# A vision block's FFN1 and q, k, V projections as three float32r products of split halves

### What does this kernel compute?

```python
h = tok(x) ; h = concat(cls_tok, h)                  # 64 x 197 x 256
# attention, 16 heads of 16, on layernorm(h)
q = silu(x @ Wq.T); k = silu(x @ Wk.T); v = silu(x @ Wv.T)
q_dir = q / (norm(q) + EPS); k_dir = k / (norm(k) + EPS)
scores = (q_dir . k_dir) * (norm(q) * q_scale) * (norm(k) * k_scale)
probs = softmax(where(causal, scores, -inf))
h = h + (probs @ v) @ Wo.T
# feed-forward, on layernorm(h)
y = square(relu(x @ W_fc.T)) @ W_proj.T              # 256 -> 1024 -> 256
# five steps: mem = 0.9 mem + y - (mem > 1); spike = mem > 1
h = h + sum(spikes) / 5
```

### What does the change do?

Each activation and weight of FFN1, q, k and V is held as two float32r tiles, an upper half (the value rounded to float32r) and a lower half (value minus upper half). A product becomes upper x upper + upper x lower + lower x upper, in one PSUM bank. ScalarE's copy out of the bank now writes the upper half, and a new VectorE step, `back1_rest` or `back2_rest`, writes the lower one and frees the bank. The weights are split once, on VectorE (q, k, V) and GpSimd (FFN1). To make room, SiLU is written over the tanh, the squares have two buffers instead of four with the norm product cut in four steps, the norm path shares a buffer with SiLU of V, and the spike count shares one with the ReLU. All places in the order are new.

```diff
-    "recip": (-10.787,),
-    "gate": (-4.150,),
-    "g_mm": (-9.005, -8.217, -8.002, -6.192),
+    "recip": (-9.753,),
+    "gate": (-7.957,),
+    "g_mm": (-9.372, -9.329, -8.167, -7.158),
...
-    "v_mm": (-9.148, -7.270, -5.306, -1.574),
-    "silu_v": (-8.737, -5.610, -1.744, 0.425),
+    "v_mm": (-11.056, -5.934, -4.868, -2.108),
+    "silu_v": (-9.039, -5.145, -0.988, 0.064),
...
-        "back1": ("D", [("back1_mm", m, "back1_out", m) for m in range(2)]),
+        "back1": ("D", [("back1_mm", m, "back1_rest", m) for m in range(2)]),
-        "back2": ("D", [("back2_mm", m, "back2_out", m) for m in range(2)]),
+        "back2": ("D", [("back2_mm", m, "back2_rest", m) for m in range(2)]),
...
-        r2, nwr, rinv = (th[0:2 * HEADS, j, :] for j in range(3))
-        v2 = sb("v2", [P, 4, D])
+        vflat = sb("vflat", [P, 3 * T2 + 2])
+        v2 = vflat[:, 0:4 * D].rearrange("p (t d) -> p t d", t=4)
+        r2, nwr, rinv = (vflat[0:2 * HEADS, j * T2:(j + 1) * T2] for j in range(3))
-        cn = sb("cn", [P, DC, T2])
+        cn = rr
...
 def qk(p, b, c):
+                y = psum_of("qk", c, p)[:, 0:T2]
                 for k in range(DC):
-                    mm = pe.matmul(psum_of("qk", c, p)[:, 0:T2], wqk[:, k, c * P:(c + 1) * P], lnT[:, k, :],
-                                   start=(k == 0), stop=(k == DC - 1))
+                    upper, lower = wqkH[:, k, c * P:(c + 1) * P], wqkL[:, k, c * P:(c + 1) * P]
+                    pe.matmul(y, upper, lnH[:, k, :], start=(k == 0), stop=False)
+                    pe.matmul(y, upper, lnL[:, k, :], start=False, stop=False)
+                    mm = pe.matmul(y, lower, lnH[:, k, :], start=False, stop=(k == DC - 1))
...
 def ffn1(p, b, f):
+                    upper, lower = wfcH[:, k, f * P:(f + 1) * P], wfcL[:, k, f * P:(f + 1) * P]
+                    pe.matmul(y, upper, l2H[:, k, :], start=(k == 0), stop=False)
+                    pe.matmul(y, upper, l2L[:, k, :], start=False, stop=False)
+                    mm = pe.matmul(y, lower, l2H[:, k, :], start=False, stop=(k == DC - 1))
...
 def v(p, b, t):
+                    upper, lower = lnH[:, k, n0:n0 + r], lnL[:, k, n0:n0 + r]
+                    pe.matmul(y, upper, wvH[:, k, :], start=(k == 0), stop=False)
+                    pe.matmul(y, upper, wvL[:, k, :], start=False, stop=False)
+                    mm = pe.matmul(y, lower, wvH[:, k, :], start=False, stop=(k == DC - 1))
...
+            def norm(p, b, c):
+                pe.wait_ge(s_sq, 4 * p + c + 1)
+                if c == 0:
+                    wait_free(pe, "norm", 0, p)
+                mm = pe.matmul(psum_of("norm", 0, p)[0:2 * HEADS, 0:T2], hrows[:, c, :], sq[:, c % 2, :], start=(c == 0), stop=(c == 3))
...
 def silu_v(p, b, t):
+                if t == 0:
+                    dve.wait_ge(s_rn, 12 * (p + 1))
...
+            def split_proj(p, b, part):
+                if p > 0:
+                    return
+                upper, lower, whole = ((wqkH, wqkL, wqkf), (wvH, wvL, wvf))[part]
+                dve.wait_ge(s_wp, 16 * len(projections))
+                dve.tensor_copy(upper[:, :, :], whole).then_inc(s_psplit, 1)
+                dve.wait_ge(s_psplit, 2 * part + 1)
+                dve.tensor_tensor(lower[:, :, :], whole, upper[:, :, :], ALU.subtract).then_inc(s_psplit, 1)
+
+            def back1_rest(p, b, m):
+                dve.wait_ge(s_ln, 2 * p + m + 1)
+                dve.tensor_tensor(lnL[:, m, :], psum_of("back1", m, p)[:, 0:T2], lnH[:, m, :],
+                                  ALU.subtract).then_inc(free_of("back1", m, p), 1)
+
+            def back2_rest(p, b, m):
+                dve.wait_ge(s_l2, 2 * p + m + 1)
+                dve.tensor_tensor(l2L[:, m, :], psum_of("back2", m, p)[:, 0:T2], l2H[:, m, :],
+                                  ALU.subtract).then_inc(free_of("back2", m, p), 1)
```

More of the change, by code:

```diff
@@ L97 @@
 STEPS_AT = {
[L98 to L115, removed]
-    "recip": (-10.787,),
-    "gate": (-4.150,),
-    "g_mm": (-9.005, -8.217, -8.002, -6.192),
-    "q_hat": (-8.590, -7.689, -7.434, -5.912),
-    "part0_q": (-8.092, -5.805, -2.468, -1.612),
-    "rest_q": (-6.103, -2.792, -2.434, -1.953),
@@ L122 @@
-    "part1_q": (-5.779, -2.219, -0.993, 0.032),
-    "part2_q": (-3.764, -2.159, 4.501, 5.216),
-    "restack": (-15.501, -13.578, -10.220, -9.824, -5.988, -5.623, -5.216, -2.057, 0.329, 0.526, 1.185, 6.568),
-    "v_mm": (-9.148, -7.270, -5.306, -1.574),
-    "tanh_v": (-8.406, -6.155, -4.088, 0.681),
-    "silu_v": (-8.737, -5.610, -1.744, 0.425),
-    "part0_v": (-7.435, -4.262, -0.735, 4.639),
-    "rest_v": (-0.575, 9.731, 11.737, 12.933),
-    "part1_v": (-1.210, 11.581, 13.834, 17.996),
@@ L131 @@
[L131 to L143, removed]
[3 rows of a table removed]
-    "exp": (21.600, 23.728, 24.734, 25.762, 27.785, 28.197, 30.473, 31.757, 32.535, 32.748, 34.748, 35.146,
[12 rows of a table removed]
[L160 to L175, removed]
@@ L176 @@
-    "spikes": (83.631, 83.938, 84.435, 84.712, 85.101, 87.673, 89.572, 89.768, 90.119, 90.308, 90.524, 92.252),
-    "store": (107.645,),
+    "load_x": (-53.622,),
+    "embed_mm": (-35.650, -35.058, -34.041, -32.815, -31.458, -30.874),
+    "embed_out": (-32.100, -29.990),
+    "turn1_mm": (-29.124, -28.666),
+    "turn1_out": (-28.484, -28.092),
+    "stats1": (-28.598, -27.827),
+    "rstd1": (-27.461,),
+    "apply1": (-24.369, -24.009, -23.433, -23.331),
+    "back1_mm": (-23.993, -23.379),
@@ new lines @@
+    "back1_out": (-22.899, -22.672),
+    "back1_rest": (-22.685, -22.316),
+    "split_proj": (-43.583, -33.963),
+    "qk_mm": (-21.578, -20.639, -19.964, -18.909),
+    "tanh_qk": (-20.976, -20.889, -19.539, -18.381),
+    "silu_qk": (-21.356, -20.693, -18.530, -18.015),
+    "square": (-20.332, -19.970, -17.908, -17.172),
+    "norm_mm": (-19.516, -18.134, -17.503, -17.165),
+    "split_w": (-0.023, 7.100),
+    "norm_out": (-16.921,),
+    "over_norm": (-17.481, -16.865, -15.191, -14.746, -14.573, -14.267, -14.205, -13.075, -12.042, -11.824,
+        -11.652),
@@ new lines @@
+    "recip": (-9.753,),
+    "gate": (-7.957,),
+    "g_mm": (-9.372, -9.329, -8.167, -7.158),
+    "q_hat": (-8.860, -8.310, -7.152, -5.943),
+    "part0_q": (-8.437, -7.912, -6.656, -2.076),
+    "rest_q": (-7.681, -3.704, -3.222, -1.738),
+    "part1_q": (-7.503, -3.078, -1.784, 0.101),
+    "part2_q": (-5.834, -3.213, 3.054, 3.557),
+    "restack": (-14.395, -14.142, -13.450, -11.788, -10.374, -9.508, -9.182, -8.427, -8.234, -8.041, -6.683,
+        -5.835),
+    "v_mm": (-11.056, -5.934, -4.868, -2.108),
@@ new lines @@
+    "tanh_v": (-10.233, -5.234, -3.258, -1.543),
+    "silu_v": (-9.039, -5.145, -0.988, 0.064),
+    "part0_v": (-5.866, 0.055, 0.697, 6.532),
+    "rest_v": (-6.259, 2.108, 10.059, 13.288),
+    "part1_v": (-1.494, 11.002, 13.040, 18.343),
+    "part2_v": (10.891, 12.217, 13.295, 23.882),
+    "score": (4.797, 5.118, 5.236, 6.554, 6.572, 6.915, 6.960, 7.835, 8.844, 10.062, 11.411, 11.660, 13.342,
+        13.755, 14.520, 15.034, 15.726, 16.572, 16.925, 17.982, 19.403, 21.858, 22.549, 24.359, 24.954,
+        26.068, 28.579, 28.826, 31.805, 32.478, 32.565, 33.935),
@@ new lines @@
+    "smax": (4.987, 5.778, 5.890, 7.048, 7.515, 7.846, 8.471, 9.185, 9.831, 10.628, 11.887, 12.158, 13.736,
+        14.207, 14.580, 14.771, 16.479, 16.966, 17.198, 18.414, 19.852, 22.988, 24.111, 24.553, 26.211,
+        28.557, 31.710, 32.010, 32.626, 33.753, 33.922, 33.953),
+    "max_mm": (15.844, 34.945),
+    "max1": (16.580, 35.495),
+    "max_rest": (16.490, 35.240),
+    "max2": (18.227, 35.988),
+    "max3": (18.931, 36.238),
+    "max_rows": (-0.094, 27.879),
[3 rows of a table added]
+    "exp": (21.605, 23.064, 23.620, 24.510, 26.838, 27.562, 30.099, 31.406, 32.394, 32.488, 34.272, 34.459,
[12 rows of a table added]
@@ new lines @@
+    "o_div": (29.616, 29.964, 42.837, 44.485, 45.329, 52.737, 54.992, 56.225),
+    "ot_mm": (50.485, 56.419),
+    "ot_out": (54.649, 55.667),
+    "wo_mm": (58.076, 59.087),
+    "residual": (59.191, 59.330),
+    "turn2_mm": (60.171, 60.396),
+    "turn2_out": (59.478, 61.613),
+    "stats2": (61.150, 61.175),
+    "rstd2": (58.736,),
+    "apply2": (64.869, 65.140, 65.385, 65.787),
+    "back2_mm": (66.370, 66.628),
+    "back2_out": (66.660, 66.814),
+    "back2_rest": (66.781, 67.118),
+    "ffn1_mm": (68.198, 68.711, 69.679, 70.612, 70.869, 71.771, 76.024, 78.087),
@@ L178 @@
+    "relu": (68.617, 70.281, 72.092, 72.993, 73.057, 74.512, 76.456, 79.754),
+    "square_relu": (69.538, 69.995, 70.123, 72.806, 74.629, 75.283, 77.227, 80.787),
+    "ffn2_mm": (79.569, 80.833, 82.062, 82.100, 84.715, 84.807, 85.781, 87.112),
+    "spikes": (83.094, 83.243, 83.685, 85.243, 85.613, 87.436, 88.501, 89.014, 90.116, 90.485, 90.896, 91.143),
+    "store": (85.572,),
 }
@@ L251, in program @@
         clsT = sb("clsT", [P, DC])
-        wqk = sb("wqk", [P, DC, 2 * D])
-        wv = sb("wv", [P, DC, D])
+        wqkH = sb("wqkH", [P, DC, 2 * D], F32R)
```

(126 more changed lines are left out.)

### What does the profiler show before the change?

The page is one execution under the profiler, slowest core; times in us unless marked ns, Lnnn a source line. Parts: engine busy times, 40 slices in busy tenths (PEclk is TensorE's granted clock), DMA queues, the critical chain, the costliest instruction groups (busy, mean ns, idle before and its releaser), DMA issues.

```text
span 2283.1 us, 52137 instructions
## 1 busy us (share of the span) xinstructions
PE 2133.2 (93%) x17024; PEld 1397.4 (61%) x17024; DVE 1787.6 (78%) x7228; ACT 1468.9 (64%) x4001; POOL 1109.3 (49%) x2372
## 2 busy tenths in 40 slices
PE   4689999999999999999999999999999999999886
PEld 2456666666666666666666666666666666666554
DVE  4477888878888887888887788888788888878863
ACT  2367666667666667766666776666776666677652
POOL 2344545455454555544555545454554545555421
PEclk7779999999999999999999999999999999999998
DMA  3222221122222112222112222211222221121100
GB/s 122 65 65 65 73 73 45 40 62 73 72 73 65 35 50 71 72 73 73 47 38 62 73 73 73 71 35 51 63 73 73 73 66 33 51 71 51 51 9 15
DMA packets 73468, 138.03 MB, mean 60 GB/s; under 512 B 14064, under 2 KB 64240, under 8 KB 68848
## 3 DMA queue, kind: packets, MB, share of 16 engines
q1 hardware_dynamic: 73200, 134.69, 20.0%
HBM read 43.07 MB, written 12.91 MB: 25 GB/s over the span
## 4 chain that ended last, share of the span: by engine, by line
PE 69%; DVE 16%; ACT 5%; DMA 4%; issue 3%; POOL 2%; SPq 0%; ACTq 0%; DVEq 0%
PE bankD L571 14%; PE bankD L582 10%; PE bankD L423 9%; PE bankD L465 8%; PE bankD L562 4%; DMA kst<-part 4%; DVE th L773 4%; DVE cn L840 3%; PE bankT L523 3%; PE bankD L473 3%; PE bankT L521 3%; PE bankS L500 3%; DVE p L807 2%; ACT bankT L694 2%; PE bankD L433 2%
## 5 line engine op out<-in xcount | busy, mean ns | idle before, releaser
L691 ACT ACTIVATE p<-bankT 128x266 f16<-128x266 f32 x1024 | 398.9, 390 | 462.2 <-PE bankT L523 342.9
L807 DVE TENSOR_TENSOR p<-bankT,p 128x266 f16<-128x266 f32 x1024 | 429.9, 428 | 143.5 <-ACT bankT L694 135.2
L796 DVE CUSTOM_DVE_ANT_0 bankS<-bankS,rowmask 128x197 f32<-128x197 f32 x1024 | 409.1, 400 | 0.0
L694 ACT ACTIVATE bankT<-bankT 128x266 f32<-128x266 f32 x1024 | 384.1, 384 | 0.0
L582 PE MATMUL bankD<-hs,wproj 128*128 128x394 f32 x1024 | 381.4, 500 | 0.0
L571 PE MATMUL bankD<-l2T,wfc 128*128 128x394 f32 x1024 | 379.2, 503 | 0.8 <-issue 0.8
L792 DVE CUSTOM_DVE_ANT_0 bankS<-bankS,rowmask 69x69 f32<-69x69 f32 x1024 | 236.7, 231 | 169.9 <-PE bankS L500 169.7
L934 POOL TENSOR_TENSOR hs<-rr 128x394 f32<-128x394 f32 x256 | 214.8, 844 | 250.8 <-ACT rr L707 250.0
L423 PE MATMUL bankD<-x_sb,wtok 128*128 128x392 f32 x768 | 289.6, 503 | 8.1 <-DMA btok<-b_tok 8.1
L523 PE MATMUL bankT<-keymask,eyeb 128*128 128x197 bf16 x1024 | 255.4, 252 | 0.0
L521 PE MATMUL bankT<-qst,kst 99*128 99x197 bf16 x1024 | 253.8, 250 | 0.0
(11 more groups left out here) (109 smaller groups left out, 5551.5 us busy)
## 6 DMA issues: line engine op xcount, KB each, us to landing
qst<-part SPq DMA_DIRECT2D x192, 197.0 KB, 3.4
kst<-part SPq DMA_DIRECT2D x192, 197.0 KB, 3.1
x_sb<-x_t SPq DMA_DIRECT2D x32, 1176.0 KB, 5.7
out_t<-cn SPq DMA_DIRECT2D x32, 394.0 KB, 2.9
qst<-mp SPq DMA_DIRECT2D x192, 6.2 KB, 1.9
wfc<-w_fc SPq DMA_DIRECT2D x1, 1024.0 KB, 7.1
wproj<-w_proj SPq DMA_DIRECT2D x1, 1024.0 KB, 9.1
wtok<-w_tok SPq DMA_DIRECT2D x1, 768.0 KB, 4.2
```

The source lines that it names most:

```text
L691: act.activation(p1[:, n % 2, 0:PCOLS], psum_of("st", n, p)[:, 0:PCOLS], ACT.Exp)
L694: act.activation(psum_of("st", n, p)[:, 0:PCOLS], psum_of("st", n, p)[:, 0:PCOLS], ACT.Exp).then_inc(s_p1, 1)
L796: dve.tensor_tensor_reduce(out=tail, in0=tail, in1=rowmask[:, TAIL:PCOLS], scale=1.0, scalar=2 * NEG, op0=ALU.add, op1=ALU.max, accum_out= ...
L807: dve.tensor_tensor(p2[:, n % 2, 0:PCOLS], psum_of("st", n, p)[:, 0:PCOLS], p1[:, n % 2, 0:PCOLS], ALU.subtract).then_inc(free_of("st", n, ...
```

### How long did it take before?

| | |
|---|---|
| median of 3 runs | 2285.57 us (2282.22 to 2286.5) |
| the profiled execution | 2285.05 us |
| its span | 2283.1 us |
| TensorE products busy | 2133.2 us (93%) |
| TensorE weight loads busy | 1397.4 us (61%) |
| VectorE busy | 1787.6 us (78%) |
| ScalarE busy | 1468.9 us (64%) |
| GpSimd busy | 1109.3 us (49%) |
| mean granted TensorE clock | 0.973 of full speed |

### Did it help?

New time over old: 0.9705, so faster.

| | before | after |
|---|---|---|
| median | 2285.24 us (4 runs) | 2217.45 us (4 runs, 2216.1 to 2218.46) |
| ratio to before | 1 | 0.9705 (95% interval 0.9688 to 0.9722) |
| span of the profiled execution | 2283.1 us | 2214.3 us |
| TensorE busy, and the rest of the span | 2133.2 and 149.9 us | 2033.3 and 181.0 us |
| VectorE busy | 1787.6 us | 1844.5 us |

The kernel is about 68 us faster. TensorE is busy for 99.9 us less and out of work for 31.1 us more; the two make up the 68.8 us of the span.

A forecast was written before the change was run, and what follows sets the result against it. The prediction took TensorE, 93% busy, to bound the kernel, with VectorE second. It summed 2286 - 108 (cheaper products) + 42 (norm path and fuller VectorE) to 2220 us, range 2160 to 2275.

The forecast's parts named there:

- cheaper products: On TensorE, float32r products for FFN1, q, k (88 us) and V (about 19 us) were to shed about 108 us.
- four subtractions for each pair: On VectorE, four added steps of about 561 ns per pair, 72 us together, making its waits show more on TensorE.
- the new order and buffers: Narrowed norm path and shared buffer, priced together with the fuller VectorE at 1.3 us a pair, about 42 us.
- The price of a chunk: On TensorE, an FFN1, q or k chunk was to take 1.11 us in place of 1.34, 0.23 us less.
- everything shed would come out: The sum took TensorE's whole 108 us of shed work off the kernel's time.
- The strongest way to the other side: TensorE's three float32r weight loads per product do not hide; kernel ends at about 2315 us; chance of slower 0.17.
- The order and the norm path: Reciprocal 0.38 slots ahead of the first gate product, 1.78 before; SiLU of V waits for the gate; within 42 us.

### Why the prediction came out right, and where its steps missed

The main cause of the gain is the cheaper products. With float32 products put back into the changed kernel, everything else kept, it took 2296.28 us in place of 2217.45 us, 1.0040 and 0.9705 of the kernel before. The forecast of 2220 us was 2.6 us off, but that closeness is luck: one of its two terms was too large by about as much as the other was wrong.

| term | predicted | measured |
|---|---|---|
| cheaper products | -108 us | -67 us without the VectorE subtractions, -77 us with them |
| four subtractions for each pair | part of +42 us | +26 us |
| the new order and buffers | part of +42 us | -26 us |
| sum | -66 us | -67 us (-26 - 67 + 26) |

The measured sum takes the order and buffers first, then the products, then the subtractions. What the new products bring in the old order was not run.

**The products.** The prediction priced a chunk of three float32r products at 0.23 us less than its float32 form, all of them at 108 us, and took all of it as bound. The price of a chunk held: from the start of the bf16 product ahead of it to the next start behind it, the median of a chunk that stands alone is 1.21 us, and 1.44 us with float32 products in the same order. The step that was mis-sized is that everything shed would come out. When only the products changed, TensorE's busy time fell by 96 us with the subtractions in place, and 81 us of the span came out; without the subtractions it fell by 90 us, and 69 us came out. TensorE's own waits grew by 15 and 20 us. Why its busy time fell by less than the 108 us of the price stays open. The page "FP8 and Floating Point Precision" of the Trainium skill, in TensorE Precision Notes, says that a true float32 product goes through the array in four passes. An estimate from that figure, taking one pass for a float32r product, puts three of them at three quarters of one float32 product. The trace is near this estimate for chunks in a row, where 1.08 of 1.34 us is 0.81.

**The weight loads.** The strongest way to the other side was that three loads for each product would not hide. They do: products of 394 columns follow each other at 0.18 us, and those of a V chunk of 128 tokens, with 256 columns, at 0.12 us, with a load of about 190 ns for each. The 2315 us named for that case do not follow from its terms either: half of 72 us on top of 2286 us is 2322 us.

**The subtractions.** They take 564 ns each, as forecast from a step of 561 ns, and put 67 us on VectorE. Removing them alone, with the number of products kept, brought 26 us (2192.82 us), with TensorE's busy time unchanged. In the trace TensorE waits for them for 18.9 us at the q and k products and 15.0 us at the transposes that take a freed bank next, both for nearly every pair, and for 1.2 us once at FFN1. VectorE, 83% busy, has room for the work. By these waits, what comes next on TensorE has to wait for the hand-over from ScalarE to VectorE; the run takes the hand-over and VectorE's work away together and does not tell their shares apart.

**The order and the norm path.** This step failed. The prediction read the reciprocal's place, 0.38 slots ahead of the gate product in place of 1.78, as a longer stall, and priced the order as a cost. TensorE's wait for the gate went from 24.3 us to 25.7 us with the new places alone, and it was 25.7 us as well with the shared buffers and float32 products. It is 30.2 us in the changed kernel and 30.3 us without the subtractions, so the larger part of its growth goes with the cheaper products. VectorE's SiLU of V waited for the gate for 1.4 us in all. The places are turns in each engine's queue; they do not say when a step runs, so the distance from a place in one queue to a place in another gave no stall. The new places by themselves made the kernel before faster, 2259.28 us or 0.9879 of it. The scores' waits for row maxima and restacked keys fell there from 27.1 to 5.7 us; the output projection's wait fell by 15.4 us too, but a new one of 20.4 us ahead of the gate product took that back. The buffers shared with the norm path cost nothing that was measured: with them as well, and the same float32 work, the kernel stood at 0.9887.

So the sum came out right because the products brought 41 us less than forecast, and the subtractions and the order, forecast at 42 us together, cancelled at 26 us each. That the shed time no longer comes out whole shows in a further cut: with two of the three products (one mixed term left out) the kernel took 2151.22 us, 69 us less; TensorE's busy time fell by 124 us, and 65 us of the span came out. What stays open is how much of a lost microsecond belongs to each of the interleaved waits, and which places bring the order's 26 us.

### What carries over to other kernels?

Price a product by the distance between starts in the trace, counted from the product ahead of the group, and then ask how much of the time shed comes out; of TensorE's busy time it was about four fifths here at 93% busy, and about half at the next cut, as VectorE came close. A step that sits between a copy and the product that needs it can cost time even on an engine with room. Read a reordered queue by the waits it leaves, and test the order apart from the arithmetic: here it paid 26 us, as much as the added stage cost.

### What did the runs show of the hardware?

A float32r product of 394 columns behind another takes 0.18 us, one of 256 columns 0.12 us, each with its own weight load. Behind a bf16 product of 197 columns the first one shows 0.27 us to the next start, but it starts 0.02 us after that product's start, where a bf16 or a float32 product starts 0.09 us after it (1113.71 to 1113.80 and 1156.04 to 1156.13 above). Counted from the bf16 product's start, a chunk alone takes 1.19 us and a chunk behind another 1.08 us. Of the 0.11 us between them 0.09 us is the bf16 product's own, so only about 0.02 us is left that keeping chunks together could save, an estimate from these rows. The V chunk of 69 tokens agrees: 0.79 us from the bf16 product's start is 0.08 us for that product and 0.12 us for each of the six.
